# SiLU as one ScalarE activation, in pairs over two PSUM banks, in place of tanh with a VectorE step

## What was changed

- u and the gate are each computed by one ScalarE activation (SiLU) from PSUM; the VectorE steps, the tile cv and the scaling of three weights by one half are dropped.
- Of the four SiLU tiles of u in a unit, two are evaluated at one slot and two at slots of their own; likewise for the gate. The gate's projection uses both banks pa and pc in place of pc alone.
- The negated mean and the variance plus epsilon of the LayerNorms, and the copy of the convolution's three halo columns, go from VectorE to ScalarE.
- The slot tables are set anew, and two counters are split (names and declarations left out below).

```diff
-X_PE, X_ACT = (0, 0, 4, 15), (0, 2, 9, 18)
-CONV_PE, CV_ACT, U_DVE = (2, 2, 2, 2, 10, 11, 18, 18), (4, 5, 10, 10, 11, 15, 20, 20), (4, 11, 17, 21)
-XD_PE, XD_ACT = (20, 30), 31
-DT_PE, DT_ACT = (32, 34, 39, 43), (35, 35, 39, 39, 40, 40, 42, 42, 43, 44, 48, 51)
-DT_DVE, LN_ACT, DELTA_DVE = (38, 39, 39, 40, 47, 51, 52, 53), 55, (54, 54, 55, 55)
-DU_GP = (57, 59, 61, 63)
+X_PE, X_ACT = (1, 2, 4, 11), (3, 3, 16, 17)
+CONV_PE, U_ACT = (2, 2, 2, 2, 11, 12, 15, 15), (8, 8, 20, 24)
+XD_PE, XD_ACT = (17, 17), 28
+DT_PE, DT_ACT = (27, 34, 38, 39), (31, 35, 36, 39, 39, 40, 44, 46, 47, 47, 48, 51)
+DT_DVE, LN_ACT, DELTA_DVE = (35, 39, 39, 41, 48, 49, 49, 50), 52, (50, 50, 50, 51)
+DU_GP = (54, 55, 55, 62)
...
-Z_PE, Z_ACT, Z_DVE = (20, 26, 58, 60), (24, 33, 60, 62), (23, 34, 59, 61)
-LAST_Z_PE, LAST_Z_ACT, LAST_Z_DVE = (0, 7, 21, 34), (19, 20, 32, 36), (21, 27, 39, 40)
...
-UD_ACT, OPEN_PE, EV_ACT = (-7, -5), 5, (36, 36)
-YT_PE, GATE_DVE = (38, 42), (41, 42)
-ACC_VE, ACC_POOL = 3, 8
-
...
+M1_ACT, LAST_M1_ACT, M2_ACT = (21, 32), (-11, 21), (49, 81)
...
@@ -387,11 +383,12 @@
             nc.gpsimd.memset(ident[:], 0.0).then_inc(s_a, 1)
             nc.gpsimd.memset(one[:], 1.0).then_inc(s_const, 1)
             nc.gpsimd.memset(mhalf[:], -0.5).then_inc(s_const, 1)
+            nc.gpsimd.memset(eps[:], EPS).then_inc(s_const, 1)
...
-            gp.wait_ge(s_const, 3)
-            gp.wait_ge(s_half, 2)
+            gp.wait_ge(s_const, 4)
+            gp.wait_ge(s_load, LOADS)
...
                     for w, p, _ in due_rows(s, q, single(POW1_GP), single(LAST_POW1_GP)):
-                        gp.wait_ge(s_var1, 2 * w + p + 1)
+                        gp.wait_ge(s_eps1, 2 * w + p + 1)
...
+            def moments(mv, nm, rs, s_eps):
+
+                nc.scalar.activation(nm, mv[:, :, 0], ACT.Copy, scale=-1.0)
+                nc.scalar.activation(rs, mv[:, :, 1], ACT.Identity, bias=eps[:, 0:1]).then_inc(s_eps, 1)
+
...
-            act.wait_ge(s_const, 3)
-            nc.scalar.activation(ln1[:], one[:], ACT.Tanh)
+            act.wait_ge(s_const, 4)
+            nc.scalar.activation(ln1[:], one[:], ACT.Silu)
...
                     for v, c in due(s, q, X_ACT, first=FIRST_X_ACT):
+                        if c == 0 and v % 2:
+                            act.wait_ge(s_cp, KT * v)
+                            nc.scalar.activation(xs[:, :, 0:HALO], xs[:, :, L:L + HALO], ACT.Copy).then_inc(s_halo, 1)
                         act.wait_ge(s_x, KT * v + c + 1)
...
-                    for v, at in due(s, q, CV_ACT, first=FIRST_CV_ACT):
-                        c, part = divmod(at, 2)
-                        m = KT * v + c
...
-                            nc.scalar.activation(cv[:, c % 2, :], bank(v, c), ACT.Identity,
-                                                 bias=convb[:, c:c + 1]).then_inc(s_cv, 1)
-                        else:
-                            act.wait_ge(s_cv, 2 * m + 1)
-                            nc.scalar.activation(bank(v, c), bank(v, c), ACT.Tanh,
-                                                 bias=convb[:, c:c + 1]).then_inc(s_cv, 1)
+                    for v, c in due(s, q, U_ACT, first=FIRST_U_ACT):
+                        act.wait_ge(s_cp, KT * v + c + 1)
+                        if 2 * v + c // 2 >= 3:
+                            act.wait_ge(s_ud, 2 * (2 * v + c // 2 - 2))
+                        nc.scalar.activation(u[:, slot_of(v, c), c % 2, :], bank(v, c), ACT.Silu,
+                                             bias=convb[:, c:c + 1]).then_inc(s_u, 1)
                     if s == -1 and q == SETUP:
...
-                        nc.scalar.activation(zg[:, c, :], z_bank(g, c), ACT.Tanh, scale=0.5).then_inc(s_zt, 1)
+                        nc.scalar.activation(zg[:, c, :], dt_bank(c), ACT.Silu).then_inc(s_zg, 1)
...
+                    for w, p, _ in due_rows(s, q, single(M1_ACT), single(LAST_M1_ACT)):
+                        act.wait_ge(s_var1, 2 * (2 * w + p + 1))
+                        moments(mv1[:, p], nm1[:, p], rs1[:, p], s_eps1)
+                    for w, p, _ in due_rows(s, q, single(M2_ACT)):
+                        act.wait_ge(s_var2, 2 * (2 * w + p + 1))
+                        moments(mv2[:, p], nm2[:, p], rs2[:, p], s_eps2)
...
-            def row_moments(stats, mv, nm, rs, s_var):
-
-                nc.vector.bn_aggr(mv[:, 0, :], stats[:, 0, :])
-                link(nc.vector.bn_aggr(mv[:, 1, :], stats[:, 1, :]))
-                nc.vector.tensor_scalar(nm, mv[:, :, 0], -1.0, None, ALU.mult)
-                nc.vector.tensor_scalar(rs, mv[:, :, 1], EPS, None, ALU.add).then_inc(s_var, 1)
-
-            dve.wait_ge(s_load, LOADS)
-            nc.vector.tensor_scalar(convw[:], convw[:], 0.5, None, ALU.mult).then_inc(s_half, 1)
-            nc.vector.tensor_scalar(convb[:], convb[:], 0.5, None, ALU.mult).then_inc(s_half, 1)
+            def row_moments(stats, mv, s_var):
+
+                for t in range(2):
+                    nc.vector.bn_aggr(mv[:, t, :], stats[:, t, :]).then_inc(s_var, 1)
...
-                if v < UNITS:
+                if v < UNITS and v % 2 == 0:
                     if v:
                         dve.wait_ge(s_cp, KT * v)
-                    if v % 2 == 0:
-                        nc.vector.memset(xs[:, :, 0:HALO], 0.0).then_inc(s_halo, 1)
-                    else:
-                        nc.vector.tensor_copy(xs[:, :, 0:HALO], xs[:, :, L:L + HALO]).then_inc(s_halo, 1)
+                    nc.vector.memset(xs[:, :, 0:HALO], 0.0).then_inc(s_halo, 1)
...
-                    if s == 0 and q == SETUP:
-                        dve.wait_ge(s_load3, LOADS3)
-                        nc.vector.tensor_scalar(woT[:], woT[:], 0.5, None, ALU.mult).then_inc(s_half, 1)
-                    for v, c in due(s, q, U_DVE, first=FIRST_U_DVE):
-                        dve.wait_ge(s_cv, 2 * (KT * v + c + 1))
-                        if 2 * v + c // 2 >= 3:
-                            dve.wait_ge(s_ud, 2 * (2 * v + c // 2 - 2))
-                        nc.vector.scalar_tensor_tensor(out=u[:, slot_of(v, c), c % 2, :], in0=bank(v, c), scalar=1.0,
-                                                       in1=cv[:, c % 2, :], op0=ALU.add,
-                                                       op1=ALU.mult).then_inc(s_u, 1)
...
-                    for g, c in due_z(s, q, Z_DVE, LAST_Z_DVE):
-                        dve.wait_ge(s_zt, KT * g + c + 1)
-                        nc.vector.scalar_tensor_tensor(out=zg[:, c, :], in0=zg[:, c, :], scalar=1.0,
-                                                       in1=z_bank(g, c), op0=ALU.add,
-                                                       op1=ALU.mult).then_inc(s_zg, 1)
...
+                        elif v >= 2:
+                            pe.wait_ge(s_zg, KT * (v - 2) + c + 3)
                         elif v:
                             pe.wait_ge(s_delta, KT * (v - 1) + c + 3)
-                            if c and v >= 2:
-                                pe.wait_ge(s_zg, KT * (v - 1))
...
+                            pe.wait_ge(s_spv, KT * v + c - 1)
+                        elif v:
+                            pe.wait_ge(s_zg, KT * (v - 1) + c + 1)
                         elif c:
-                            pe.wait_ge(s_u, KT * (v + 1))
-                            if v:
-                                pe.wait_ge(s_zg, KT * (v - 1) + 2)
+                            pe.wait_ge(s_u, KT)
...
-                            if c >= 2:
-                                pe.wait_ge(s_zg, KT * g + c - 1)
-                            else:
-                                pe.wait_ge(s_delta, KT * g + c + 3)
-                                pe.wait_ge(s_zg, KT * g)
+                            pe.wait_ge(s_zg, KT * g + max(c - 1, 0))
                         elif c == 0:
+                            pe.wait_ge(s_xdc, g + 2)
+                        elif c == 1:
                             pe.wait_ge(s_u, KT * (g + 2))
-                        elif c == 2:
-                            pe.wait_ge(s_delta, KT * (g + 1) + 4)
-                        else:
-                            pe.wait_ge(s_zg, KT * g + c)
+                        else:
+                            pe.wait_ge(s_delta, KT * (g + 1) + c + 1)
                         for a in range(MT):
-                            last = mm(z_bank(g, c), winT[:, a, DI + c * P:DI + (c + 1) * P], xz[:, g % 2, a, :],
+                            last = mm(dt_bank(c), winT[:, a, DI + c * P:DI + (c + 1) * P], xz[:, g % 2, a, :],
                                       a == 0, a == MT - 1)
...
-                        pe.wait_ge(s_half, 3)
```

More of the change, by code:

```diff
@@ L44 @@
+XD_PE, XD_ACT = (17, 17), 28
+DT_PE, DT_ACT = (27, 34, 38, 39), (31, 35, 36, 39, 39, 40, 44, 46, 47, 47, 48, 51)
+DT_DVE, LN_ACT, DELTA_DVE = (35, 39, 39, 41, 48, 49, 49, 50), 52, (50, 50, 50, 51)
+DU_GP = (54, 55, 55, 62)
 FIRST_X_PE, FIRST_X_ACT = (0, 1, 2, 3), (0, 1, 2, 3)
```

(82 more changed lines are left out.)

## The program it belongs to

```python
x, z = split(hidden @ in_proj_w.T)                 # 512 channels each
u = silu(causal_conv4(x) + conv_b)
dt_low, B, C = split(u @ x_proj_w.T)               # 16, 16, 16 columns
delta = softplus(dt_low @ dt_proj_w.T + 2 * dt_proj_b)
dA = exp(delta * A)                                # 16 states per channel, A = -exp(A_log)
state = dA * state + delta * B * u                 # scan along the sequence
y = sum_n(state * C) + u * D
out = (y * silu(z)) @ out_proj_w.T
h = layernorm(hidden + out)
result = layernorm(h + relu(h @ w1 + b1) @ w2 + b2)
# layernorm(x) = (x - mean) / sqrt(var + 1e-5), no gain, no shift
```

## The kernel as it stood

| | before |
|---|---|
| median of 3 runs, us | 1082.27 (1079.97 to 1092.38) |
| the profiled execution: its time / its span, us | 1082.01 / 1080.1 |
| VectorE (DVE) busy, us | 982.5 (91%) |
| GpSimd (POOL) busy, us | 921.4 (85%) |
| TensorE (PE) busy, us | 911.0 (84%) |
| ScalarE (ACT) busy, us | 712.4 (66%) |

### Profiler output for the unedited kernel

One profiled execution on the slowest core, in us unless ns is written; L12 is line 12 of the kernel. 1 busy time (PEld: TensorE's weight loads), 2 busy tenths in 40 slices (PEclk: granted clock), 3 DMA queues, 4 the chain that ended last, 5 costly groups with the idle time before them and its releaser, 6 DMA issues. The chain is left out here.

```text
span 1080.1 us, 14588 instructions
## 1 busy us (share of the span) xinstructions
PE 911.0 (84%) x4416; PEld 647.2 (60%) x4416; DVE 982.5 (91%) x1421; ACT 712.4 (66%) x1362; POOL 921.4 (85%) x446
## 2 busy tenths in 40 slices
PE   7496648988899989988899989988889987769976
PEld 3143445667656765656756766667746665647865
DVE  0379999999999999999999999999999999999950
ACT  2764665668756786568746877568746787567733
POOL 2199999989989999989989989988989899989820
PEclk9798779999999999999999989999999999789998
DMA  6234544535434445444345454445344443222200
GB/s 209 71 114 169 167 145 139 172 124 175 141 128 151 159 153 160 151 144 160 140 129 170 137 175 130 161 149 169 120 145 135 151 162 110 63 73 73 66 14 26
DMA packets 87581, 143.97 MB, mean 133 GB/s; under 512 B 11088, under 2 KB 24912, under 8 KB 87504
## 3 DMA queue, kind: packets, MB, share of 16 engines
q1 hardware_dynamic: 87504, 143.05, 41.3%
HBM read 138.30 MB, written 4.72 MB: 132 GB/s over the span
## 5 line engine op out<-in xcount | busy, mean ns | idle before, releaser
L420 POOL TENSOR_TENSOR dbu<-du,bbc 128x1024 f32<-128x1024 f32 x224 | 525.2, 2366 | 0.1
L513 ACT ACTIVATE dA<-delta,A 128x512 f32<-128x512 f32 x448 | 300.2, 686 | 106.0 <-DVE gd L746 73.7
L433 POOL TENSOR_TENSOR gg<-h,cbc 128x1024 f32<-128x1024 f32 x112 | 264.7, 2363 | 62.6 <-DVE h L718 50.5
L823 PE MATMUL y<-ident,gd 128*128 128x128 f32 x1152 | 168.7, 284 | 54.9 <-DVE gd L746 47.3
L823 PEld LDWEIGHTS y<-ident,gd 128*128 128x128 f32 x1152 | 136.2, 145 | 88.9 <-DVE gd L746 64.5
L718 DVE TENSOR_TENSOR_SCAN dA<-dA,dbu 128x512 f32<-128x512 f32 x144 | 170.2, 1210 | 3.4 <-POOL dbu L420 2.4
L746 DVE TENSOR_TENSOR gd<-dA,cbc 128x512 f32<-128x512 f32 x252 | 164.7, 675 | 0.0
L718 DVE TENSOR_TENSOR_SCAN h<-dA,dbu 128x512 f32<-128x512 f32 x112 | 132.2, 1205 | 6.3 <-POOL dbu L420 4.8
L718 DVE TENSOR_TENSOR_SCAN dA<-dA,state,dbu 128x512 f32<-128x512 f32 x108 | 134.5, 1270 | 0.1
L812 PE MATMUL pb<-x1T,w 128*128 128x256 f32 x416 | 112.7, 419 | 21.4 <-ACT x1b L633 11.5
L823 PE MATMUL y<-ident,gg 128*128 128x128 f32 x896 | 118.9, 277 | 0.0
(11 more groups left out here) (149 smaller groups left out, 1372.1 us busy)
## 6 DMA issues: line engine op xcount, KB each, us to landing
bbc<-bc_rows SPq DMA_DIRECT2D x224, 256.0 KB, 3.7
cbc<-bc_rows SPq DMA_DIRECT2D x224, 256.0 KB, 3.4
xT<-in_xT SPq DMA_DIRECT2D x8, 512.0 KB, 5.5
xz<-in_xT SPq DMA_DIRECT2D x8, 512.0 KB, 5.0
out<-y SPq DMA_DIRECT2D x16, 256.0 KB, 3.7
bbc<-bc_rows SPq DMA_DIRECT2D x32, 128.0 KB, 3.0
cbc<-bc_rows SPq DMA_DIRECT2D x32, 128.0 KB, 2.9
w<-in_w SPq DMA_DIRECT2D x2, 1024.0 KB, 8.0
```

Of the source, the lines that this page charges most:

```text
L420: nc.gpsimd.tensor_tensor(dbu[:, t % DB_RING, :].rearrange("p (a l) -> p a l", a=2), du[:, slot_of(s, 2 * half)], bbc[:, t % B_RING, :].un ...
L433: nc.gpsimd.tensor_tensor(gg[:, j % GG_RING, :].rearrange("p (a l) -> p a l", a=parts), h[:, j % H_RING, :].rearrange("p (a l) -> p a l", ...
L513: nc.scalar.activation(dA[:, i % DA_RING, :], delta[:, slot_of(s, k), b, :], ACT.Exp, scale=A[:, k, n:n + 1]).then_inc(s_da, 1)
L823: step = nc.tensor.matmul(y[:, at[0], at[1]:at[1] + P], src[:, a * width + tb * P:a * width + (tb + 1) * P], ident[:], start=fresh, stop=T ...
```

## Measured

New time over old: 0.9524, so faster.

The kernel takes 1035.53 us (median of 4 runs, 1033.59 to 1036.38) against 1087.33 us before in the same session: a ratio of 0.9524, with a 95% interval of 0.945 to 0.960. The profiled execution spans 1034.4 us, 45.7 us less than before.

A forecast was written before the change was run, and what follows sets the result against it. VectorE was taken to bound the kernel. Of 8.5 us per unit gainable down to GpSimd, 4.6 stays after reloads and waits, 37 us over eight units: 1082 minus 37 gives 1045 us, range 1018 to 1082.

The forecast's parts named there:

- VectorE bounds the kernel: Where the change acts, VectorE sets the time: busy 125.6 and 126.3 us in two steady units of 127 us.
- the work taken from it: VectorE loses gate step, convolution step, negated mean and halo copy: 92.0 us, 11.5 per unit, all on the path.
- The unit of 127 us: The steady stretch of the kernel, eight in all, taken as 127 us long and used to count every engine's load.
- the room between VectorE and GpSimd: GpSimd's idle time in steady units, 10.3 and 6.8 us, about 8.5 per unit or 68 us over eight units.
- mostly not work: VectorE's negated mean, 41.7 us in all, takes 1304 ns each for two elements per partition, mostly not work.
- The floor set by GpSimd: VectorE falls to about 114.5 us per unit, below GpSimd's 118.5, so only 8.5 of 11.5 us can be gained.
- The twelve reloads per unit: On ScalarE, six SiLU groups between exponentials force twelve function table reloads per unit, 15.4 us.
- the price of the reloads: SiLU groups delay decay tiles 3 to 4 us each; with GpSimd's scan waits, 4.6 of 8.5 us per unit stays.
- the tail behind the last scan hardly changes: The kernel's end, after its last scan, was claimed to hardly change; no size given.
- GpSimd is the next limit: After VectorE, GpSimd limits the units next: busy 116.7 and 120.2 us in two units of 127 us.

## Afterwards

### Why the time fell by nearly 5%, and where the forecast held

The main cause, outright: VectorE no longer stands still behind GpSimd in 36 tiny instructions. In the kernel before, most of the 32 negated means of the LayerNorms (two elements per partition, 1304 ns each on average) and the four copies of the convolution's three halo columns (2516 ns) waited, while counted as busy, until an instruction of GpSimd ended: 26 of the means and all the copies took over 0.4 us, and each of these ended 0.02 to 0.03 us after one of GpSimd's. With only these steps (and the variance plus epsilon, 5.0 us) moved to ScalarE, the old tanh and the old slots kept, the kernel took 1032.49 us; with them left on VectorE as reductions of one or two elements, which took 147 to 156 ns, 1034.92 us; the whole change took 1035.53. With SiLU and the new slots but the small steps back on VectorE it took 1076.77 us against 1082.15 before. So SiLU, the part that the change is named for, brought 0.7% together with its slots and nothing on top of the small steps. A unit (512 positions, eight in the kernel) went from 123.3 to 116.1 us with the whole change, and to 115.8 with the small steps alone.

The Trainium skill's page SBUF — State Buffer, section Who interferes with whom, has the rule: `copy` and `tensor_scalar` can, when their operands allow it, enter a mode that takes the port pair which VectorE shares with GpSimd, and whoever comes second waits for the whole instruction, while `tensor_reduce` never does on this chip. The trace agrees: one of the negated means began 0.07 us behind a product of GpSimd and ended 0.02 us after it, and the reduction took 155 ns with GpSimd as busy as ever (114.2 us per unit). Some waits went on through a second instruction of GpSimd (up to 4.86 us, with GpSimd's at 2.37), which is longer than the rule says. The ports themselves no run here shows; that the form of the instruction decides, and not its place, is shown.

Point by point:

- That VectorE bounds the kernel held: it was busy for 122.2 us of a unit's 123.3. So did the work taken from it: 92.0 us forecast, 92.3 measured (982.5 us before, 890.2 after).
- The unit of 127 us, by which the forecast counted, did not hold. Its windows of 127 us were 3% longer than a unit, which takes 123.3 us from start to start. The share of each engine and the room between VectorE and GpSimd (8.5 us forecast, 8.8 measured) hardly depend on this, and so it did little harm; but the 114.5, 118.5 and 102 us for VectorE, GpSimd and ScalarE are figures of such windows, and in a unit of the changed kernel they are 109.9, 114.3 and 99.7.
- That the negated mean was "mostly not work" held, and the form of the instruction was the reason. The forecast counted it as one term of 92 us among others; it and the halo copy were the whole of it. That the total came out right without this being seen is in part luck: the sum did not say which of its terms would bring the gain.
- The floor set by GpSimd held: its work is 114.2 to 114.5 us per unit in every run that kept it, and with the reloads taken away a unit takes 114.3. This is why the terms do not add. The small steps alone bring a unit from 123.3 to 115.8 us; 1.5 us per unit above GpSimd's work, 12 us in all, are left for SiLU's 41 us to use.
- The twelve reloads per unit held: 91 more loads over the kernel, 11.4 per unit, at 1283 ns, and ScalarE's busy time rose by 103.6 us, 13 per unit, where the forecast had about 15. The Trainium skill's page ScalarE: Activation LUTs, section What ACT_TABLE_LOAD costs, gives the same 1283 ns and adds 1.38 us of drain, 2.66 us per switch; the trace here shows no such gap on ScalarE: the 49 loads before an exponential had 0.9 us of idle time before them in all, and behind a load the next activation starts 0.01 us later (median).
- The term that was mis-sized is the price of the reloads: the forecast took them, with GpSimd's waits for the scan, to eat "nearly half of the gain", 3.9 us per unit or 31 us. With tanh in place of SiLU in the same single activation, so that the 91 loads fell away, the kernel took 1020.34 us and a unit 114.3 in place of 116.1: the reloads cost 1.8 us per unit, 12 to 15 us in all. They hold up the decay tiles (VectorE waited 19.0 us for them in 5.2 units, 4.4 without the reloads), but the loads are 14.6 us per unit and these waits 3.6: three tiles lie ahead of the scan, and much of each pause is used up there. By itself that made the forecast of 1045 us some 16 to 19 us too slow; the tail, below, took part of it back.
- That the tail behind the last scan hardly changes did not hold: it grew by 6.5 us, from 44.7 to 51.2, while the stretch from the first scan to the last fell by 52.3 us. What made the tail longer was not taken apart; without the reloads it is 48.9 us, with the small steps alone 46.8.
- 12 to 15 us of cost against the 12 us that SiLU could still use: that fits the whole change (1035.53 us) being no faster than its small steps alone (1032.49 us).
- That GpSimd is the next limit was only half of it. With a quarter of GpSimd's product with C left out, GpSimd fell to 107.0 us per unit, and the kernel still took 1030.81 us, 116.2 per unit: VectorE's 110.0 us and its waits, mostly for decay tiles, are a second floor at about 116.

Left open: what the new slots alone do, and what SiLU does in the old slots. Neither was tried.

### What to carry to other kernels

A tiny instruction with a long mean time may be a wait in disguise: look at when it ends, and at what ended then on the neighbouring engine, before counting it as work to be moved. On a VectorE that shares its time with a busy GpSimd, a small scalar operation or copy from SBUF to SBUF can be rewritten as a reduction over one or two elements at no cost to any other engine (147 to 156 ns each here). Copies of one element out of PSUM needed no such help: 144 of them took 146 ns on average beside the same GpSimd work. And when one engine is relieved by several steps at once, add up the gains only as far as the next engine's load; what lies beyond pays nothing, while its costs (here table loads) are still paid. Measure the length of a repeating unit from one instruction to the same one of a later unit, not by a window that seems to fit.

### What the runs showed that I had not expected

- The wait passes on: with the small steps back behind SiLU, the second of the two LayerNorm operations waited too (576 ns on average in place of 156), and two negated means took 4.86 us each, as long as two of GpSimd's instructions of 2.37 us. The halo copies of the kernel before did so too: three of the four took 3.0 to 3.5 us and ended with the second of GpSimd's instructions.
- GpSimd's own instructions kept their time throughout (2.36 to 2.38 us on average for 1024 columns), whatever VectorE did beside them.
